# A new issue order on VectorE, ScalarE, GpSimd and TensorE in an attention and FP4 feed-forward kernel

## The edit

The calls in the lists of VectorE, ScalarE, GpSimd and TensorE are put in another order. No call is added, dropped or moved to another engine, and functions, tiles and DMA transfers stay as they are. VectorE has operations that read PSUM (save_gu, gate_times_up, add_attention, score_max) or one input from SBUF (block maxima, moments, reciprocals) in other places relative to GpSimd's products. The middle of the ScalarE and VectorE lists and smaller moves are left out below.

```diff
@@ -482,52 +482,52 @@
  w_over_scale(1)
  w_over_scale(2)
  rstd(0, 1)
+ rstd(0, 2)
  w_round_up(1)
- w_round_up(2)
  rstd(1, 0)
  w_times_scale(1, 1)
- rstd(0, 2)
+ w_round_up(2)
+ rstd(1, 1)
  w_over_scale(3)
  rstd(0, 3)
- rstd(1, 1)
- rstd(1, 2)
  w_over_scale(4)
  w_round_up(3)
+ rstd(1, 2)
  z_over_scale(1)
+ z_scale_high(1)
+ z_scale_high(2)
+ z_scale_low(1)
+ z_scale_low(2)
  z_over_scale(2)
- z_scale_high(1)
- z_scale_low(1)
- z_scale_high(2)
- z_scale_low(2)
  h_over_scale(0)
  h_over_scale(2)
- rstd(1, 3)
...
@@ -625,89 +625,89 @@
...
+ silu_of_gate(0, 0)
  normalise(2, 0)
  normalise(2, 1)
- exps(3, 0)
- w_magnitude(4)
- save_gu(5)
- exps(3, 1)
- silu_of_gate(0, 0)
  silu_of_gate(0, 1)
+ silu_of_gate(1, 0)
  z_magnitude(1)
  z_magnitude(2)
  silu_of_gate(1, 1)
- silu_of_gate(1, 0)
  save_zT(1)
  h_magnitude(0)
  silu_of_gate(2, 0)
- save_probsT(3)
  silu_of_gate(2, 1)
  h_magnitude(1)
+ save_probsT(3)
+ silu_of_gate(3, 1)
  silu_of_gate(3, 0)
...
@@ -1042,249 +1042,249 @@
...
  w_scale_high(0)
- w_reciprocal(3)
+ w_inverse(3)
+ w_round_back(1)
  w_scale_low(0)
- w_round_back(1)
+ w_times_scale(0, 0)
  w_times_scale(0, 1)
- w_times_scale(0, 0)
  norm_shift(0)
- w_block_scale(4)
- w_tops(1)
+ w_times_scale(1, 0)
  prob_inverse(1)
+ score_max(2)
  moments(0, 3, 0)
- add_attention(1, 0)
- add_attention(1, 1)
- moments(1, 1, 0)
- mean_and_variance(0, 2, 0)
- mean_and_variance(0, 2, 1)
  moments(0, 3, 1)
- variance_plus_eps(0, 2)
- w_times_scale(1, 0)
- moments(1, 1, 1)
- score_max(2)
+ z_block_max(0)
  mean_and_variance(0, 3, 0)
  mean_and_variance(0, 3, 1)
  score_bias(2)
+ z_block_scale(0)
+ add_attention(1, 0)
+ add_attention(1, 1)
+ z_inverse(0)
+ moments(1, 1, 0)
+ moments(1, 1, 1)
+ prob_inverse(2)
+ mean_and_variance(1, 1, 0)
+ mean_and_variance(1, 1, 1)
+ variance_plus_eps(0, 3)
  w_round_back(2)
- w_inverse(3)
+ z_scale_high(0)
+ variance_plus_eps(1, 1)
+ w_times_scale(2, 1)
+ z_over_scale(0)
+ save_gu(2)
+ w_block_max(4)
+ score_max(3)
+ z_round_up(0)
+ z_scale_low(0)
+ w_block_scale(4)
+ norm_shift(1)
  w_times_scale(2, 0)
- w_times_scale(2, 1)
- mean_and_variance(1, 1, 0)
- prob_inverse(2)
- mean_and_variance(1, 1, 1)
- save_gu(2)
- z_block_max(0)
- z_block_scale(0)
- z_inverse(0)
- z_scale_high(0)
- z_over_scale(0)
- variance_plus_eps(0, 3)
- z_scale_low(0)
- variance_plus_eps(1, 1)
+ z_round_back(0)
+ score_bias(3)
+ w_reciprocal(4)
+ z_times_scale(0, 0)
+ w_inverse(4)
+ z_times_scale(0, 1)
+ w_tops(1)
  add_attention(2, 0)
  add_attention(2, 1)
  moments(1, 2, 0)
  moments(1, 2, 1)
- z_round_up(0)
+ save_gu(4)
  mean_and_variance(1, 2, 0)
  mean_and_variance(1, 2, 1)
- z_round_back(0)
- variance_plus_eps(1, 2)
- norm_shift(1)
- z_times_scale(0, 0)
- z_times_scale(0, 1)
- w_reciprocal(4)
- score_max(3)
- score_bias(3)
- w_inverse(4)
- norm_shift(2)
  z_block_max(1)
  w_top_of_matrix(1)
  z_block_scale(1)
- save_gu(4)
+ variance_plus_eps(1, 2)
+ w_top_exponent(1)
+ w_round_back(3)
+ w_round_up(4)
+ norm_shift(2)
  z_inverse(1)
+ w_round_back(4)
+ gate_times_up(0, 0)
+ w_exponent(1)
  z_block_max(2)
+ w_exponent_inverse(1)
  z_block_scale(2)
- w_top_exponent(1)
- w_round_up(4)
- w_round_back(3)
- w_round_back(4)
+ prob_inverse(3)
  z_inverse(2)
- w_exponent(1)
- gate_times_up(0, 0)
- prob_inverse(3)
  gate_times_up(0, 1)
  h_block_max(0)
- w_exponent_inverse(1)
- w_scale_high(1)
  z_round_up(1)
- z_round_up(2)
  h_block_scale(0)
  z_round_back(1)
+ gate_times_up(1, 0)
+ z_times_scale(1, 0)
+ z_times_scale(1, 1)
  h_inverse(0)
- z_times_scale(1, 0)
+ gate_times_up(1, 1)
+ h_row_top(0)
+ h_block_max(1)
+ z_round_up(2)
+ w_scale_high(1)
+ h_block_scale(1)
+ h_round_up(0)
  z_round_back(2)
- z_times_scale(1, 1)
- gate_times_up(1, 1)
- gate_times_up(1, 0)
- h_block_max(1)
+ h_row_top(1)
+ h_round_back(0)
+ h_inverse(1)
+ gate_times_up(2, 0)
+ h_over_scale(1)
+ gate_times_up(2, 1)
+ w_scale_low(1)
  w_times_scale(3, 0)
+ h_round_up(1)
+ z_times_scale(2, 0)
+ z_times_scale(2, 1)
+ w_times_scale(3, 1)
  w_times_scale(4, 0)
- h_block_scale(1)
- h_row_top(0)
- w_scale_low(1)
- h_row_top(1)
- h_inverse(1)
+ h_block_max(2)
+ w_times_scale(4, 1)
  wrap_down()
- h_round_up(0)
- h_over_scale(1)
- h_round_back(0)
- w_times_scale(3, 1)
- gate_times_up(2, 0)
- gate_times_up(2, 1)
...
+ gate_times_up(7, 1)
  h_exponent_inverse(5)
  gate_times_up(7, 0)
- gate_times_up(7, 1)
- add_down(1)
  h_block_max(7)
- h_times_scale(4, 0)
+ add_down(2)
+ h_block_scale(7)
  h_times_scale(5, 0)
- h_block_scale(7)
- h_times_scale(4, 1)
+ h_times_scale(5, 1)
  h_inverse(7)
  h_round_up(6)
- h_times_scale(5, 1)
  h_row_top(6)
+ h_exponent_inverse(6)
  h_row_top(7)
- add_down(2)
+ h_exponent_inverse(7)
  add_down(3)
- h_exponent_inverse(6)
- h_exponent_inverse(7)
- h_round_back(6)
  h_scale_high(6)
  h_scale_high(7)
+ h_round_back(6)
+ h_scale_low(6)
  h_times_scale(6, 0)
- h_scale_low(6)
+ add_down(4)
+ h_exponent(5)
+ h_times_scale(6, 1)
  h_round_up(7)
- h_times_scale(6, 1)
  h_round_back(7)
  h_times_scale(7, 0)
- add_down(4)
- h_exponent(5)
+ h_scale_low(7)
+ h_times_scale(7, 1)
+ add_down(5)
  h_exponent(6)
  h_exponent(7)
- add_down(5)
- h_scale_low(7)
- h_times_scale(7, 1)
  add_down(6)
  add_down(7)
@@ -1451,80 +1451,80 @@
  score(0)
  transpose_probs(0)
  transpose_tops(0)
+ score(1)
+ mix(0)
  spread_exponents(0)
- mix(0)
- score(1)
  transpose_probs(1)
+ score(2)
  mix(1)
- score(2)
  transpose_gu(0)
  transpose_gu(1)
  transpose_gu(2)
  transpose_gu(3)
  transpose_probs(2)
+ score(3)
  mix(2)
  transpose_gu(4)
  transpose_gu(5)
- score(3)
  transpose_z(0)
  transpose_tops(1)
  gate_and_up(0, 0)
  gate_and_up(0, 1)
+ spread_exponents(1)
  gate_and_up(0, 2)
- spread_exponents(1)
- transpose_probs(3)
  gate_and_up(1, 0)
  gate_and_up(1, 1)
  gate_and_up(1, 2)
+ transpose_probs(3)
  transpose_z(1)
  gate_and_up(2, 0)
  gate_and_up(2, 1)
  gate_and_up(2, 2)
+ gate_and_up(3, 0)
+ gate_and_up(3, 1)
+ gate_and_up(3, 2)
  mix(3)
- gate_and_up(3, 0)
  transpose_dn(0)
  transpose_dn(1)
  transpose_dn(2)
+ transpose_z(2)
  transpose_dn(3)
- transpose_dn(4)
- transpose_z(2)
- gate_and_up(3, 1)
- gate_and_up(3, 2)
  gate_and_up(4, 0)
  gate_and_up(4, 1)
+ transpose_dn(4)
  gate_and_up(4, 2)
+ gate_and_up(5, 0)
  transpose_h(0, 0)
  transpose_h(0, 1)
- gate_and_up(5, 0)
  gate_and_up(5, 1)
  gate_and_up(5, 2)
  transpose_h(1, 0)
  transpose_h(1, 1)
  transpose_z(3)
  down(0)
+ transpose_h(2, 0)
  gate_and_up(6, 0)
  gate_and_up(6, 1)
  gate_and_up(6, 2)
- transpose_h(2, 0)
- transpose_h(2, 1)
+ down(1)
  gate_and_up(7, 0)
  gate_and_up(7, 1)
+ transpose_h(2, 1)
  gate_and_up(7, 2)
- down(1)
  transpose_h(3, 0)
  transpose_h(3, 1)
  down(2)
  transpose_h(4, 0)
+ transpose_h(4, 1)
  down(3)
- transpose_h(4, 1)
  transpose_h(5, 0)
  down(4)
  transpose_h(5, 1)
+ down(5)
  transpose_h(6, 0)
- down(5)
  transpose_h(6, 1)
+ down(6)
  transpose_h(7, 0)
- down(6)
  transpose_h(7, 1)
  down(7)
```

More of the change, by code:

```diff
@@ L484, in _ @@
             rstd(0, 1)
+            rstd(0, 2)
             w_round_up(1)
-            w_round_up(2)
             rstd(1, 0)
             w_times_scale(1, 1)
-            rstd(0, 2)
+            w_round_up(2)
+            rstd(1, 1)
             w_over_scale(3)
             rstd(0, 3)
-            rstd(1, 1)
-            rstd(1, 2)
             w_over_scale(4)
             w_round_up(3)
+            rstd(1, 2)
             z_over_scale(1)
+            z_scale_high(1)
+            z_scale_high(2)
+            z_scale_low(1)
+            z_scale_low(2)
             z_over_scale(2)
-            z_scale_high(1)
-            z_scale_low(1)
-            z_scale_high(2)
-            z_scale_low(2)
             h_over_scale(0)
             h_over_scale(2)
-            rstd(1, 3)
+            scale_times_exponent(0)
             h_scale_high(0)
             h_scale_high(1)
-            scale_times_exponent(0)
+            half_of_down_exponent()
+            h_scale_low(0)
             scale_times_exponent(1)
-            h_scale_low(0)
             h_scale_low(1)
[L511 to L514, removed]
             scale_times_exponent(2)
@@ L517, in _ @@
             h_scale_low(2)
+            rstd(1, 3)
+            h_over_scale(3)
+            z_over_scale(3)
+            out_factor(0)
+            out_factor(1)
+            z_scale_high(3)
+            z_scale_low(3)
             h_over_scale(4)
+            h_over_scale(5)
+            h_scale_high(4)
             scale_times_exponent(4)
-            half_of_down_exponent()
-            out_factor(0)
-            h_scale_high(4)
             h_scale_low(4)
-            h_over_scale(5)
-            out_factor(1)
+            h_over_scale(6)
+            scale_times_exponent(5)
+            h_scale_high(5)
             out_factor(2)
             out_factor(3)
-            h_over_scale(6)
-            h_scale_high(5)
-            scale_times_exponent(5)
             h_scale_low(5)
@@ L626, in save_hT @@
                                hT_bank(part)[:, 0:len(chunks) * P], ACT.Copy).then_inc(hT_saved, 1)
```

(183 more changed lines are left out.)

## What the kernel has to compute

```python
def fp4_quant_dequant(x):          # blocks of 16 along the last dim
    scale = maximum(max(abs(xb)) / 6.0, 1e-12)
    idx = searchsorted([0.25, 0.75, 1.25, 1.75, 2.5, 3.5, 5.0], abs(xb / scale))
    return [0, 0.5, 1, 1.5, 2, 3, 4, 6][idx] * sign(xb) * scale

def xattn(q, ctx):                 # ctx is both keys and values
    return softmax(q @ ctx.T) @ ctx

def ffn(x, w_gate, w_up, w_down):  # fp4_linear quantises both x and w
    return fp4_linear(silu(fp4_linear(x, w_gate)) * fp4_linear(x, w_up), w_down)

# x (16, 512, 256), ctx (16, 64, 256), w_gate and w_up (704, 256), w_down (256, 704), float32
x = x + xattn(layernorm(x), ctx)
x = x + ffn(layernorm(x), w_gate, w_up, w_down)
```

## Baseline

| | before |
|---|---|
| median of 3 runs | 124.62 us (124.57 to 125.1) |
| profiled execution, own time | 125.63 us |
| its slowest core's span | 123.8 us (the cores: 121.2 to 123.8) |
| VectorE busy | 105.7 us (85%), 262 instructions |
| TensorE matmul busy | 87.5 us (71%) |
| ScalarE busy | 59.8 us (48%) |
| GpSimd busy | 57.2 us (46%) |
| TensorE busy, 100 to 110 us | 9.78 of 10 us |
| VectorE busy, 100 to 110 us | 9.93 of 10 us |

### Its profile

The page is one execution under the profiler, slowest core; times in us unless marked ns, Lnnn a source line. Parts: engine busy times, 40 slices in busy tenths (PEclk is TensorE's granted clock), DMA queues, the critical chain, the costliest instruction groups (busy, mean ns, idle before and its releaser), DMA issues.

```text
span 123.8 us, 1821 instructions; the slowest of 8 cores (121.2 to 123.8 us)
## 1 busy us (share of the span) xinstructions
PE 87.5 (71%) x552; PEld 56.6 (46%) x552; DVE 105.7 (85%) x262; ACT 59.8 (48%) x97; POOL 57.2 (46%) x74
## 2 busy tenths in 40 slices
PE   0153336929879736978169974867989899979991
PEld 0143206707756622433123553324475557858870
DVE  0627799699999995999999499999999999999831
ACT  4003089440483779852152476813756337745530
POOL 6072769937152448342500039754735675570100
PEclk9999999999999999999955999999999999999999
DMA  3799980000000000000000000000000000202031
GB/s 79 183 290 281 299 307 23 0 0 3 0 0 5 0 0 0 3 0 0 0 0 0 0 3 5 3 0 0 0 0 0 0 5 0 93 0 85 0 127 42
DMA packets 2969, 5.68 MB, mean 46 GB/s; under 512 B 336, under 2 KB 720, under 8 KB 2960
## 3 DMA queue, kind: packets, MB, share of 16 engines
q1 hardware_dynamic: 2960, 5.57, 14.5%
HBM read 4.52 MB, written 1.05 MB: 45 GB/s over the span
## 4 chain that ended last, share of the span: by engine, by line
DVE 47%; PE 21%; issue 15%; DMA 8%; SPq 2%; ACT 2%; POOL 1%; DVEq 0%
DMA w_v<-w_dn_dram 8%; PE gu_ps L1421 8%; DVE h_hl L1017 6%; DVE ln_stats L724 3%; DVE gu_hl L840 3%; DVE h L947 3%; DVE x L886 3%; DVE h_scale L954 3%; DVE h_grid L1009 3%; DVE h L1001 3%; PE down_ps L1444 2%; PE att_ps L1444 2%; DVE ln_shift L739 2%; ACT zT L601 2%; DVE w_v L820 2%
## 5 line engine op out<-in xcount | busy, mean ns | idle before, releaser
L1421 PE MATMUL gu_ps<-wgu,zT 128*128 128x512 f16 (+1 forms) x144 | 34.3, 395 | 4.9 <-DVE h L947 3.8
L1421 PEld LDWEIGHTS gu_ps<-wgu,zT 128*128 128x128 f16 x144 | 14.5, 105 | 22.9 <-issue 10.0
L417 POOL TENSOR_TENSOR h<-h,h_inv 128x704 f32<-128x704 f32 x7 | 11.7, 1675 | 23.0 <-DVE h_inv L963 23.0
L611 ACT ACTIVATE silu<-gu_ps,gu_exp 128x256 f32<-128x256 f32 (+1 forms) x16 | 8.7, 553 | 16.4 <-PE gu_ps L1421 16.4
L404 POOL TENSOR_TENSOR w_v<-w_v,w_inv 128x1024 f32<-128x1024 f32 (+2 forms) x5 | 11.0, 2200 | 9.3 <-DVE w_inv L769 9.3
L625 ACT ACTIVATE hT<-hT_ps 128x640 f16<-128x640 f16 (+1 forms) x16 | 11.5, 752 | 7.0 <-PE hT_ps L1432 7.0
L398 POOL TENSOR_TENSOR ln_rstd<-ln_vareps,minus_half 128x2 f32<-128x2 f32 x8 | 7.7, 968 | 9.5 <-DVE ln_vareps L734 9.4
L1444 PE MATMUL down_ps<-wd,hT 128*128 128x256 f16 x55 | 10.4, 274 | 0.9 <-DVE x L1025 0.9
L1312 PE MATMUL att_ps<-ctxT_c,xT_in 128*128 128x64 f32 x32 | 7.8, 426 | 3.7 <-DMA xT_in<-xT_dram 3.7
L947 DVE SCALAR_TENSOR_TENSOR h<-gu_ps,gu_exp,silu 128x256 f32<-128x256 f32 (+1 forms) x16 | 8.7, 566 | 1.9 <-ACT silu L611 1.8
L746 DVE TENSOR_REDUCE w_scale<-w_v 128x32 f32<-128x512 f32 (+3 forms) x6 | 5.5, 911 | 5.5 <-DMA w_v<-w_gu_dram 5.0
(11 more groups left out here) (131 smaller groups left out, 204.9 us busy)
## 6 DMA issues: line engine op xcount, KB each, us to landing
x_in<-x_dram SPq DMA_DIRECT2D x4, 256.0 KB, 9.6
xT_in<-xT_dram SPq DMA_DIRECT2D x4, 256.0 KB, 9.7
out_dram<-x SPq DMA_DIRECT2D x3, 256.0 KB, 2.1
w_v<-w_dn_dram SPq DMA_DIRECT2D x2, 352.0 KB, 10.2
w_v<-w_gu_dram SPq DMA_DIRECT2D x2, 256.0 KB, 3.4
w_v<-w_gu_dram SPq DMA_DIRECT2D x1, 512.0 KB, 8.0
w_v<-w_gu_dram SPq DMA_DIRECT2D x1, 384.0 KB, 9.6
out_dram<-x SPq DMA_DIRECT2D x2, 128.0 KB, 1.7
```

The lines of the kernel that those rows point to most:

```text
L417: pool.tensor_tensor(v, v, over_h_blocks(h_inv[:, n]), ALU.mult).then_inc(h_v_ready[n], 1)
L611: act.activation(by_chunk(silu[n % 2][:])[:, c, :], gate_view()[:, c, :], ACT.Silu, scale=gu_exp[:, 0:1]).then_inc(silu_ready if part else ...
L1421: last = pe.matmul(gu_ps[:, a * P:b * P], zT[q][:, t, zh, c, :], wgu[:, wh, c, a * P:b * P], start=(i == 0), stop=(i == len(steps) - 1))
```

## On the chip

Faster: a run takes 8.3% less time than it did.

| | before | after |
|---|---|---|
| median | 124.66 us (124.57 to 125.1) | 114.29 us (113.95 to 114.9) |
| ratio | | 0.9167 (0.9122 to 0.9212) |
| span of the slowest core | 123.8 us | 112.6 us |
| VectorE busy | 105.7 us | 97.1 us |
| VectorE not busy | 18.1 us | 15.5 us |

The kernel is 10.4 us faster, where 3.2 us were forecast.

A forecast was written before the change was run, and what follows sets the result against it. VectorE was taken to bound the kernel until about 110 us, with TensorE's downward products setting the end. The terms summed as 124.6 - 3.5 - 1.0 + 1.3 = 121.4 us, range 118.2 to 125.2.

The forecast's parts named there:

- Step 1: Whole kernel: VectorE, busy 105.7 of 123.8 us, bounds it until about 110 us; TensorE's downward products set the end.
- Step 2: VectorE beside GpSimd's products: three hold-ups cost 4.6 us, shorter ones 1 to 2 us more; 3.5 us taken off.
- the three: VectorE's shift at 29.09 us, low-scale product at 36.44, rounding at 59.01: excess 1.9 + 1.4 + 1.3 us, all on the path.
- Step 3: New neighbours bring fresh collisions and down(6) loses the transposition hiding its copy: together 1.3 us back.
- step 5: End of the kernel: down(6) no longer has a last-tile transposition to hide its copy; part of the 1.3 us back.
- Step 4: Ahead of the third gate product: earlier second-pair planes, less TensorE idling, part of VectorE's 1.8 us wait goes; 1 us gained.
- the earlier add_down(2): Late in the kernel: add_down(2) comes earlier and frees a bank for the later products; no size of its own.

## Afterwards

### Why the prediction was wrong: right mechanism, a third of the size

**What made the kernel faster.** VectorE bounds this kernel almost to the end, and it stood still inside its own instructions for 9.2 us in before, held up by GpSimd products that had begun just ahead; the new order leaves 1.5 us of that. This is the main cause. Eight moves in VectorE's list alone, with everything else as before, gave 118.84 us where before took 125.16 beside it (ratio 0.9482), for 6.2 us less held up; putting collisions back into the new order by five small moves took it from 0.9167 to 0.9514 of before, 4.3 us, for 4.0 us more held up. That is about one microsecond of time for each microsecond held up; in the first of the two, VectorE's idle time fell by 1.2 us as well, so not all of it is time held up. With GpSimd's products cut to an eighth and the old order kept, 7.9 us less held up gave 6.2 us (119.01 against 125.16). The rest is the order itself: with the products cut so, the new order was still 5.4 us faster (119.01 against 113.63 us), of 10.4 with whole products. By the count of instructions the hold-ups are 7.7 of the span's 11.2 us, by this comparison about half of the gain.

**Step 1, VectorE bounds the kernel until the last products.** Right for before. Its busy time fell by 8.6 us and the span by 11.2. In after TensorE is nearly as full late in the kernel (10.00 of 10 us from 90 to 100 us, VectorE 9.81), and in the chain of work that ended last VectorE's share is 22% and TensorE's 45%, where they were 47% and 21%.

**Step 2, the size of the hold-ups.** This is the step that failed. The prediction priced three of them, at 4.6 us, set the others at 1 to 2 us, and took off only 3.5. The count over all of VectorE's instructions is 9.2 us: beside the three stood 1.05 and 0.51 us in two small scale operations (128x32) of z, 0.95 and 1.31 us in planes of h, and smaller ones. The removed part is 7.7 us, over twice what the sum held. They were all in the timeline of before, for whoever sets each instruction against the usual length of its form.

**Step 3, fresh collisions and a barer end give 1.3 us back.** Somewhat too small, and not the reason for the miss, since it errs the other way. All that is held up in after is 1.5 us, none of it among the seven largest of before, and the net of 7.7 us holds it already. Two new waits for GpSimd's powers did come, 0.6 us (the shift of pair 1) and 0.4 us (a score bias). They come from GpSimd being held up in its turn: its power beside VectorE's two-input operations took up to 2.14 us where it takes about 0.7 elsewhere. The end cost half a microsecond more (step 5).

**Step 4, 1 us from TensorE's feed.** Right in kind, too small. The planes of pair 1 were finished 7.5 us earlier (53.8 instead of 61.3 us), ahead of the normalisation of tile 0's product as forecast; TensorE idled 0.75 us instead of 3.08 before them; its next 18 products took 3.74 us at a granted clock of 1.00 instead of 6.04 at a mean of 0.66; and VectorE's wait of 1.8 us for the silu behind them is gone, against a new one of 0.4 us for tile 0. In all VectorE's idle time fell by 2.6 us, and most of 0.9 us came from closer packing, which the prediction did not think of. Not all of the 2.6 us is the order's: VectorE's waits for input transfers fell from 7.6 to 6.2 us, though the transfers are the same, and they vary among the kernels here (6.9 us in both orders with the products cut).

What the low clock costs on this stretch can be read among the cores of one execution of before, which all let TensorE idle 3.07 to 3.09 us there. Five of them were granted 1.2 GHz for 6.8 us between 60 and 69 us, waited 1.5 to 1.8 us for the silu, and had spans of 122.7 to 123.8 us; three had it for 3.4 us there, waited 0.5 to 0.8 us, and had 121.2 to 122.3. So the longer low stretch goes with about 1.4 us, by the means of the two groups. In after no core has one beside the product of tile 2. Where the low stretches lie elsewhere they cost little: of the cores of one execution of after, one at a mean of 0.939 had a span of 111.8 us and one at 1.000 had 112.0.

**Step 5, the end.** The forecast said that down(6) loses the transposition that hid its copy. It does: two of ScalarE's copies, 0.71 us each, stand at the end of the chain of work that ended last in after, where before's has none:

```profile
103.46 0.71 ACT hT L625
...
106.85 0.71 ACT hT L625
```

From the last plane of h to the last addition it is 4.0 us, where it was 3.5. That is half a microsecond; the tail did not get shorter, it began 11.8 us earlier. The gain from the earlier add_down(2) was not measured by itself.

**Which part of the order did it.** With the new order up to tile 0's product only, the kernel took 121.65 us (0.9702), so the weight and attention part gives 3.0 of the 8.3 points. With GpSimd's products cut to an eighth the first part gives 1.6 us and the later part 3.8 us; what the later part then lacks shows as two waits of 2.0 us, for the silu behind the late planes of pair 1 and for the down exponent, where the new order throughout has none and 1.2 us. Moving a few calls of TensorE and VectorE against the waits for TensorE gained nothing (120.27 against 118.84 us with the eight moves, 119.67 against 119.01 with the products cut). In the second of these, two waits shrank by 2.4 us together, but three new costs came: 0.9 and 1.1 us of waits, and 1.2 us in a scale operation that fell onto an addition of GpSimd's. So where the remaining half is made is not shown beyond these parts; which moves in it are needed stays open.

**The rule behind step 2.** What was held up, in before and in the new order with collisions put back, had two SBUF inputs or was a small float32 tensor_scalar operation; what ran beside a product at its usual length read PSUM or was a reduction or moments with one SBUF input (0.67 us for the maximum of z inside a product of 2.48 us). The Trainium skill, page SBUF — State Buffer, section Who interferes with whom, says that VectorE and GpSimd share a pair of ports as an exclusive lock, that a VectorE instruction with two SBUF inputs contends with a GpSimd instruction that reads SBUF, and that tensor_reduce never contends on this chip. The trace agrees: the shift of two numbers took 2.10 us beside the product and 0.15 us away from it. The same section says "Issue order, not op shape, decides who blocks." The trace agrees with that too. In before, the product of tile 7 began inside a VectorE operation with two SBUF inputs; that one kept its usual length, the product took 2.04 us where 1.52 is usual, and VectorE's next one, begun inside the product, was held up:

```profile
107.95 0.82 DVE L1001 SCALAR_TENSOR_TENSOR h<-h_mag,h 128x704 f32<-128x704 f32 x1
108.69 1.83 DVE L1017 TENSOR_TENSOR h_hl<-h_grid,h_scale_lo 128x704 f16<-128x704 f16 x1
```

```profile
92.52 1.52 POOL L417 TENSOR_TENSOR h<-h,h_inv 128x704 f32<-128x704 f32 x1 [1.84 <-DVE h_inv L963]
...
108.10 2.04 POOL L417 TENSOR_TENSOR h<-h,h_inv 128x704 f32<-128x704 f32 x1 [1.32 <-DVE h_inv L963]
```

### What to carry to other kernels

When VectorE is busy nearly all the time, set each of its instructions against the usual length of the same form before pricing a change: the sum of the excesses is time that an order can give back, here 9.2 of 105.7 us. In the three tests here each microsecond of it was worth 0.8 to 1.1 us. Start a GpSimd product right behind the VectorE operations with two SBUF inputs, and let reductions, moments and reads of PSUM fill its duration. Price such a change by the whole sum, not by the three worst rows, and look where a call that is moved to shorten a wait will land: here each such move made a new wait or a new collision.

### What the runs showed of the hardware that was not expected

- The size of an operation says nothing of what it costs beside a GpSimd product: 128x2 elements took 2.10 us, and 128x32 took 1.23 us where 0.18 is usual.
- It works both ways. GpSimd's power on 128x2 took about 0.7 us at its shortest and 2.14 us between VectorE's two-input operations.
- With GpSimd's products cut to an eighth the old order gained 4.9% and the new one 1.0% (0.9167 to 0.9078): what an engine off the critical path costs depends on the order, at nearly the same busy time of that engine (57.2 and 55.4 us with whole products).
